# Cross-attention of one transformer layer: the small matmul groups of a batch pair gathered in three places, turned probabilities in two PSUM banks

## The chip, the cores and the metric

The kernel runs on one core of one Trainium2 chip. The metric is the device time of one execution in microseconds (us). The kernel before has a median of 2796.24 us over three runs (2794.45 to 2796.63).

In the profile, PE is the matmul engine (TensorE), PEld its weight loads, DVE the vector engine, ACT the scalar engine, POOL the GpSimd engine and SP the queue that issues the DMAs.

## The reference, cut to what matters

The whole program is a cross-attention, a differential self-attention and a two-expert feed-forward network with a shared expert, each with a layer norm before it and a residual after it. The change touches the cross-attention alone:

```python
# x: 64 batches of 32 query rows of 512; ctx: 64 batches of 257 context rows of 512; 16 heads of 32
q = (layernorm(x) @ Wq.T); k = ctx @ Wk.T; v = ctx @ Wv.T      # q and k are rotated (RoPE)
attn = softmax(q @ k.T / sqrt(32))                              # per batch and head
x = x + (attn @ v) @ Wo.T
```

All of it is in float32. The large products keep that precision by splitting each factor into a high and a low part and adding three products.

## The kernel before

Four blocks follow each other: `block_a` makes the queries, `block_b` is the rest of the cross-attention, `block_c` the self-attention, `block_d` the feed-forward network. `block_b` (line 350 on) takes the 64 batches as 32 pairs. Each engine has its own program, written out by hand in the order in which it runs, and semaphores tie them together. There is no planner. The helper `phases` (line 408) runs `phase(p, ...)` for pairs 0 and 1, then loops over 14 double turns of an even and an odd pair (`u` = 1 to 14), then runs pairs 30 and 31. `par` is 0 for an even pair and 1 for an odd one.

In the phase of pair p, PE does two kinds of work. The large one is the eight projections of the next pair, p + 1: four for the keys, m = 0 to 3, then four for the values, m = 4 to 7. Each is 12 matmuls of 128x512 (`three_pass`, line 89) into one of two PSUM banks. The small one is the attention of pair p, in groups that stand between the projections ("slot" m is what stands just ahead of projection m):

- `score(p, b)`: 16 matmuls (32 records in the trace) on 32x32 tiles into the four banks `scores_b`, for batch b of the pair.
- `turn(p, b, half)`: four transposes of probabilities into one bank, `turned_b`. ACT copies them to `probs_t` (`probs_out`, line 492) before the bank is used again.
- `attend(p, b)`: 32 matmuls (64 records) of values and probabilities into one bank, `heads_b`.
- `output(u - 1)`: 12 matmuls of 128x512 once in two pairs, into the bank of `turned_b`, in the phase of an even pair. DVE adds the result to x (`add_output`, line 696) and signals `x_added`.

Slot 0 holds the first score, slot 1 the output, slot 2 the second score, slots 3 and 4 the two turns of batch 0, slot 5 the first attend and a turn, slot 6 a turn, slot 7 the second attend.

Around this, DVE takes the maxima of the scores (L657, L659), and ACT the exponentials (L484). DVE also turns the key projections into rotated keys: it multiplies with the cosines (L645), shuffles the halves (L648), and adds the sine part (L638) that POOL has multiplied (L455). After the last key sum come `last_rows` (L665 to L679, the context row 257 and the sums of the softmax) and `heads_out` (L686, L689). ACT and POOL split the context of pair p + 2 into its parts (L479 on ACT, L448 on POOL); POOL's four splits come after its four sine products.

Of the kernel before, what the change touches and what calls it, by code (L numbers as in the profile page):

```python
# [29 lines left out]
P = 128  # L30
# [3 lines left out]
TQ = 32  # L34
# [315 lines left out]
def block_b(nc, sb, pb, sem, io, x, ident, cos_k, sin_k, key_last, value_last, weights, ctx_raw, ctx_loaded):  # L350
# [24 lines left out]
    heads_hi, heads_lo = sb("heads_hi", [P, RG, P], F32R), sb("heads_lo", [P, RG, P], F32R)  # L375
    proj = [pb(f"proj_b{i}", [P, D]) for i in range(2)]
    scores = pb("scores_b", [P, RG, 512])
    turned = pb("turned_b", [P, 2, 2, P])
    heads = pb("heads_b", [P, RG, 4, TQ])

    q_loaded = [sem(f"q_loaded{i}") for i in range(2)]
    ctx_hi_ready = sem("ctx_hi_ready")
# [35 lines left out]
    with nc.Block() as block:  # L418
# [51 lines left out]
        @block.scalar  # L470
        def _(act):
            def value_out(r, m, par):
                act.wait_ge(proj_done, 8 * r + KT + m + 1)
                act.activation(values[par][:, m, :], proj[m % 2][:, :], ACT.Copy).then_inc(v_ready, 1)  # L474

            def split_hi(r, k, par, count):
                if k == 0:
                    act.wait_ge(ctx_loaded[par], 16 * count)
                act.activation(ctx_hi[par][:, k, :], ctx_raw[par][:, k, :], ACT.Copy).then_inc(ctx_hi_ready, 1)  # L479

            def exps(p, b):
                act.wait_ge(neg_max_ready, 2 * p + b + 1)
                for r in range(RG):
                    ins = act.activation(probs[b][:, r, :], scores[:, r, 0:TK], ACT.Exp, bias=neg_max[:, b, r:r + 1], scale=X_SCALE,  # L484
                                         accum_out=row_sum[:, b, r:r + 1])
                ins.then_inc(exp_done, 1)

            def probs_out(p, b, half):
                act.wait_ge(t_done, 4 * p + 2 * b + half + 1)
                if b or not isinstance(p, int) or p > 0:  # L490
                    act.wait_ge(pv_done, 2 * p + b)
                act.activation(probs_t[:, 2 * half:2 * half + 2, :, :], turned[:, :, :, :], ACT.Copy).then_inc(pt_ready, 1)

            for r in range(2):
                for k in range(KT):
                    split_hi(r, k, r, 1)
            for m in range(3):
                value_out(0, m, 0)

            def phase(p, par, projects, splits, u, first=False):  # L500
                value_out(p, 3, par)
                exps(p, 0)
                if splits:
                    for k in range(KT):
                        split_hi(p + 2, k, par, u + 2)
                exps(p, 1)
                probs_out(p, 0, 0)
                probs_out(p, 0, 1)
                if projects:
                    value_out(p + 1, 0, 1 - par)  # L510
                probs_out(p, 1, 0)
                if projects:
                    value_out(p + 1, 1, 1 - par)
                probs_out(p, 1, 1)
                if projects:
                    value_out(p + 1, 2, 1 - par)
                if par:
                    act.wait_ge(heads_ready, p + 1)
                    act.activation(heads_hi[:, :, :], heads_t[:, :, :], ACT.Copy).then_inc(heads_hi_ready, 1)

            phases(act, phase)

        @block.tensor
        def _(pe):
# [36 lines left out]
            def turn(p, b, half):  # L561
                if half == 0 and b == 0:
                    pe.wait_ge(exp_done, 2 * p + 1)
                    if not isinstance(p, int) or p > 0:
                        pe.wait_ge(pt_ready, 4 * p)
                elif half == 0:
                    pe.wait_ge(exp_done, 2 * p + 2)
                    pe.wait_ge(pt_ready, 4 * p + 2)
                else:
                    pe.wait_ge(pt_ready, 4 * p + 2 * b + 1)  # L570
                for r in range(2):
                    for c in range(2):
                        mm = pe.transpose(turned[:, r, c, :], probs[b][:, 2 * half + r, c * P:(c + 1) * P], ident[:, :])
                mm.then_inc(t_done, 1)

            def attend(p, b, par):
                if b == 0:
                    pe.wait_ge(v_ready, 4 * p + 4)
                    if not isinstance(p, int) or p >= 2:
                        pe.wait_ge(main_ready, p - 1)  # L580
                pe.wait_ge(pt_ready, 4 * p + 2 * b + 2)
                for r in range(RG):
                    for c in range(2):
                        for t in range(KT):
                            cols = slice(r * P + t * X_HEAD, r * P + (t + 1) * X_HEAD)
                            mm = pe.matmul(heads[t * X_HEAD:(t + 1) * X_HEAD, r, 2 * par + b, :], values[par][:, 2 * b + c, cols],
                                           probs_t[:, r, c, t * TQ:(t + 1) * TQ], start=(c == 0), stop=(c == 1),
                                           tile_position=(0, t * TQ))
                mm.then_inc(pv_done, 1)

            def output(v):

                pe.wait_ge(heads_hi_ready, v + 1)
                pe.wait_ge(heads_lo_ready, v + 1)
                pe.wait_ge(pt_ready, 8 * v + 8)
                three_pass(pe, turned[:, :, :, :].rearrange("p a b q -> p (a b q)"),
                           [((heads_hi[:, k, :], heads_lo[:, k, :]), (wo[0][:, k, :], wo[1][:, k, :])) for k in range(KT)])\
                    .then_inc(wo_done, 1)

# [1 line left out]
                project(0, m, 0)  # L601

            def phase(p, par, projects, splits, u, first=False):
                score(p, 0, par, u + 1)
                for slot in range(8):
                    if slot == 1 and par == 0 and not first:
                        output(u - 1)
                    if slot == 2:
                        score(p, 1, par, u + 1)
                    if slot == 3:  # L610
                        if par == 0 and not first:
                            pe.wait_ge(x_added, u)
# [12 lines left out]

            phases(pe, phase)
            output(PAIRS // 2 - 1)

        @block.vector
        def _(dve):  # L630
# [52 lines left out]
            def heads_out(p, par):  # L683
                dve.wait_ge(pv_done, 2 * p + 2)
                dve.wait_ge(last_ready, 3 * p + 3)
                dve.tensor_tensor(heads_main[:, :, :, :], heads[:, :, 2 * par:2 * par + 2, :], inv_t[:, :, :, :], ALU.mult)\  # L686
                    .then_inc(main_ready, 1)
                dve.wait_ge(main_ready, p + 1)
                dve.tensor_tensor(heads_t[:, :, par * 2 * TQ:(par + 1) * 2 * TQ],  # L689
                                  heads_main[:, :, :, :].rearrange("p r b q -> p r (b q)"),  # L690
                                  last_part[:, :, :, :].rearrange("p r b q -> p r (b q)"), ALU.add).then_inc(heads_ready, 1)

            def add_output(v):
                dve.wait_ge(wo_done, v + 1)
                row = x[:, bass.ds(v, 1), :].rearrange("p a d -> p (a d)")
                dve.tensor_tensor(row, turned[:, :, :, :].rearrange("p a b q -> p (a b q)"), row, ALU.add).then_inc(x_added, 1)

            for t in range(KT):
                key_tile(0, t, 0)
            key_sum(0, 3, 0)  # L700

            def phase(p, par, projects, splits, u, first=False):
                row_maximum(p, 0)
                if projects:
                    key_tile(p + 1, 0, 1 - par)
                    if par == 0 and not first:
                        add_output(u - 1)
                    key_tile(p + 1, 1, 1 - par)
                row_maximum(p, 1)
                if projects:  # L710
                    key_tile(p + 1, 2, 1 - par)
                    key_tile(p + 1, 3, 1 - par)
                    key_sum(p + 1, 3, 1 - par)
                last_rows(p)
                heads_out(p, par)
                if par:
                    dve.wait_ge(heads_hi_ready, u + 1)
                    dve.tensor_tensor(heads_lo[:, :, :], heads_t[:, :, :], f32(heads_hi[:, :, :]), ALU.subtract)\
                        .then_inc(heads_lo_ready, 1)

            phases(dve, phase)
            add_output(PAIRS // 2 - 1)


# [1326 lines left out]
```

## Time and profile before

| | |
|---|---|
| median of three runs | 2796.24 us |
| the profiled execution's own time | 2796.64 us |
| its span (first to last instruction) | 2794.8 us |
| granted TensorE clock, mean over the span | 0.966 of full |
| PE busy | 2610.1 us, 93% |
| DVE, ACT, POOL busy | 43%, 31%, 30% |
| `block_b`, first projection to last addition to x | about 129 to 1062 us |

The span is the time from the first instruction to the last. Some 1.8 us of the execution lie around it. A busy share is the part of a stretch in which the engine ran instructions. The granted clock is 1.00 at 2.4 GHz and 0.50 at 1.2 GHz. In a row of the timeline, a number in brackets is how long the engine was idle before, and the name behind the arrow what ended that.

### The profile page before, as it was taken

The page shows a single profiled execution, that of the slowest core. Times are in us where ns is not written, and L with a number is a line of the kernel's source. Part 1 is how long each engine was busy: PE and PEld are TensorE (multiplying, and loading weights), DVE is VectorE, ACT ScalarE, POOL GpSimd, SP SyncE. Part 2 cuts the span into 40 slices and gives each one's busy share as a digit, 9 for nine tenths or more (in the row PEclk, how much of TensorE's full clock was granted, in tenths as well). Part 3 has the DMA queues.
Part 4 walks back from the last instruction along what each step waited for, and adds up shares of the span by engine and source line. Part 5 has one row for each costly group of instructions (what it writes and reads, how often), then busy time and mean ns, then how long its engine had stood idle before and what let it go on. Part 6 is the DMA issues. An engine that isn't in the chain of part 4 may idle for free. (4 is left out here: it accounts for less than half of the span.)

```text
span 2794.8 us, 49781 instructions
## 1 busy us (share of the span) xinstructions
PE 2610.1 (93%) x21072; PEld 2114.7 (76%) x21072; DVE 1208.6 (43%) x2200; ACT 853.0 (31%) x1809; POOL 829.9 (30%) x569
## 2 busy tenths in 40 slices
PE   4899999999999984999999999994889999989999
PEld 3777777777777763888888888883567888877887
DVE  5355555555555545232332323235543443442333
ACT  2133333333334332333333333332212233231110
POOL 2633434343443420011011101103433333333222
PEclk9899999999999995999999999996999999999999
DMA  4211111111111102000000000004442332342002
GB/s 172 79 35 35 38 46 34 51 34 51 34 51 34 36 3 82 10 31 24 9 31 24 30 10 31 1 1 153 159 162 91 121 126 100 116 148 68 31 0 91
DMA packets 70574, 166.28 MB, mean 59 GB/s; under 512 B 21600, under 2 KB 22112, under 8 KB 63200
## 3 DMA queue, kind: packets, MB, share of 16 engines
q1 hardware_dynamic: 61040, 109.89, 11.6%
q0 software_dynamic: 9408, 54.53, 5.6%
q8 instruction: 100, 1.64, 0.2%
q14 instruction: 26, 0.21, 0.0%
HBM read 142.91 MB, written 26.21 MB: 61 GB/s over the span
## 5 line engine op out<-in xcount | busy, mean ns | idle before, releaser
L455 POOL TENSOR_TENSOR sin_b<-sin_b,sin_k 128x512 f32<-128x512 f32 x128 | 198.8, 1554 | 524.5 <-DVE sin_b L648 524.5
L899 POOL TENSOR_TENSOR c_rms_inv<-c_mean_sq,neg_half 128x4 f32<-128x4 f32 x32 | 32.3, 1010 | 736.5 <-DVE c_mean_sq L1101 736.5
L89 PE MATMUL proj_b<-ctx_hi,wk_hi 128*128 128x512 f32 x512 | 211.4, 413 | 9.9 <-DVE ctx_lo L633 9.9
L89 PE MATMUL proj_c<-x_t_hi,w_qk_hi 128*128 128x512 f32 x512 | 207.2, 405 | 6.8 <-PEq L776 6.8
L89 PE MATMUL proj_b<-wv_hi,ctx_hi 128*128 128x512 f32 x512 | 212.0, 414 | 0.0
L927 ACT ACTIVATE qk<-proj_c 128x512 f32<-128x512 f32 x128 | 76.7, 599 | 412.2 <-PE proj_c L89 412.2
L89 PE MATMUL proj_b<-ctx_hi,wk_lo 128*128 128x512 f32 x512 | 201.9, 394 | 0.0
L89 PE MATMUL proj_c<-x_t_hi,w_qk_lo 128*128 128x512 f32 x512 | 200.7, 392 | 0.0
L89 PE MATMUL proj_c<-x_t_lo,w_qk_hi 128*128 128x512 f32 x512 | 200.7, 392 | 0.0
L89 PE MATMUL proj_b<-ctx_lo,wk_hi 128*128 128x512 f32 x512 | 200.2, 391 | 0.0
L89 PE MATMUL proj_b<-wv_lo,ctx_hi 128*128 128x512 f32 x512 | 200.1, 391 | 0.0
L89 PE MATMUL proj_b<-wv_hi,ctx_lo 128*128 128x512 f32 x512 | 199.8, 390 | 0.0
L1229 POOL TENSOR_TENSOR r_hidden_lo<-r_relu,r_hidden_hi 128x512 fp32r<-128x512 f32 (+1 forms) x80 | 122.0, 1530 | 220.5 <-ACT r_hidden_hi L1225 220.1
L484 ACT ACTIVATE probs<-scores_b,neg_max 128x257 f32<-128x257 f32 x256 | 118.2, 475 | 201.3 <-DVE neg_max L659 201.3
L448 POOL TENSOR_TENSOR ctx_lo<-ctx_raw,ctx_hi 128x512 fp32r<-128x512 f32 x124 | 175.0, 1442 | 5.7 <-ACT ctx_hi L479 5.7
L1136 DVE SCALAR_TENSOR_TENSOR x_res<-proj_c,c_rms_inv,x_res 128x512 f32<-128x512 f32 x128 | 96.0, 750 | 169.1 <-PE proj_c L89 169.1
L474 ACT ACTIVATE values<-proj_b 128x512 f32<-128x512 f32 x128 | 76.5, 597 | 288.7 <-PE proj_b L89 288.7
L1112 DVE TENSOR_TENSOR out_t_lo<-turned_c,out_t_hi 128x512 fp32r<-128x512 f32 x64 | 44.3, 692 | 256.2 <-ACT out_t_hi L943 256.2
L645 DVE TENSOR_TENSOR cos_b<-proj_b,cos_k 128x512 f32<-128x512 f32 x128 | 88.5, 691 | 151.4 <-PE proj_b L89 151.4
L89 PE MATMUL proj_c<-w_v_hi,x_t_hi 128*128 128x256 f32 x512 | 150.3, 294 | 0.0
L89 PE MATMUL proj_c<-w_v_hi,x_t_lo 128*128 128x256 f32 x512 | 144.7, 283 | 0.0
L89 PE MATMUL proj_c<-w_v_lo,x_t_hi 128*128 128x256 f32 x512 | 144.6, 283 | 0.0
(252 smaller groups left out, 6439.8 us busy)
## 6 DMA issues: line engine op xcount, KB each, us to landing
ctx_raw<-in_ctx_main_dram SPq DMA_DIRECT2D x32, 1024.0 KB, 5.6
w_qk_raw<-in_w_qk_dram SPq DMA_DIRECT2D x8, 1024.0 KB, 4.8
w_raw<-in_w_dram SPq DMA_DIRECT2D x8, 1024.0 KB, 5.0
idle_w<-in_w_dram SPq DMA_DIRECT2D x32, 256.0 KB, 3.2
x_res<-in_x_dram SPq DMA_DIRECT2D x4, 1024.0 KB, 11.8
queries_dram<-queries SPq DMA_DIRECT2D x16, 256.0 KB, 2.0
q_pair<-queries_dram SPq DMA_DIRECT2D x32, 128.0 KB, 5.3
w_v_raw<-in_w_v_dram SPq DMA_DIRECT2D x8, 512.0 KB, 4.0
```

What stands on the lines that cost most here:

```text
L89: mm = pe.matmul(out, a, b, start=start and n == 0, stop=stop and n == len(passes) - 1)
L448: gp.tensor_tensor(ctx_lo[par][:, k, :], ctx_raw[par][:, k, :], f32(ctx_hi[par][:, k, :]), ALU.subtract)\
L455: gp.tensor_tensor(part, part, sin_k[:, 0:TKM].unsqueeze(1).broadcast_to([P, 2, TKM]), ALU.mult)\
L474: act.activation(values[par][:, m, :], proj[m % 2][:, :], ACT.Copy).then_inc(v_ready, 1)
L484: ins = act.activation(probs[b][:, r, :], scores[:, r, 0:TK], ACT.Exp, bias=neg_max[:, b, r:r + 1], scale=X_SCALE, accum_out=row_sum[:, b, ...
L645: dve.tensor_tensor(cos_part[t % 2][:, :].rearrange("p (b k) -> p b k", k=TKM), proj[t % 2][:, :].rearrange("p (b k) -> p b k", k=TKM), co ...
L899: gp.tensor_tensor(rms_inv[:, :], mean_sq[:, :], neg_half[:, :], ALU.pow).then_inc(rms_ready, 1)
L927: act.activation(dst, proj[m % 2][:, :], ACT.Copy).then_inc(proj_read, 1)
L1112: dve.tensor_tensor(out_t[1][:, f, :], turned[:, :, :].rearrange("p a q -> p (a q)"), f32(out_t[0][:, f, :]), ALU.subtract).then_inc(out_l ...
L1136: dve.scalar_tensor_tensor(x[:, g * GT + s, :], proj[s % 2][:, :], rms_inv[:, s:s + 1], x[:, g * GT + s, :], ALU.mult, ALU.add).then_inc(x ...
L1229: gp.tensor_tensor(self.split[i][1][:, m, 0:width], self.relu[m % 2][:, 0:width], f32(self.split[i][0][:, m, 0:width]), ALU.subtract)\
```

## The change

The second attend of a pair moves behind all eight projections, to the head of the next pair's phase, and stands there just before that pair's first score. The two turns of a batch become one group of eight transposes. Batch 0's stands right behind the second score, ahead of projection 2; batch 1's right behind the first attend, ahead of projection 5. So small groups stand in three places. The output moves from slot 1 to slot 4.

For the eight transposes `turned` gets two banks. `heads` loses its own bank and becomes the last 128 columns of each of the four score banks. So `attend` also waits for the exponentials that read those banks, and DVE's scaling of the heads (`heads_scaled`) waits for the next score to be finished and stands ahead of the row maximum.

On DVE `add_output` moves from behind the first key tile to the end of the phase, behind `last_rows`. PE's wait for `x_added` moves from the turn of slot 3 to the attend of slot 5. The low part of the heads (`heads_rest`) moves to behind the first key tile of the next phase. On ACT the high part (`heads_split`) moves behind the first exponentials, and the copies of batch 0's turned probabilities move ahead of the second exponentials.

```diff
-    turned = pb("turned_b", [P, 2, 2, P])
-    heads = pb("heads_b", [P, RG, 4, TQ])
+    heads = scores[:, :, 512 - 4 * TQ:512].rearrange("p r (b q) -> p r b q", q=TQ)
+    turned = pb("turned_b", [P, RG, 2, P])
...
# ACT, phase
                 exps(p, 0)
+                if par == 0 and not first:
+                    heads_split(u - 1)
                 if splits:
                     for k in range(KT):
                         split_hi(p + 2, k, par, u + 2)
-                exps(p, 1)
                 probs_out(p, 0, 0)
                 probs_out(p, 0, 1)
+                exps(p, 1)
...
# PE, attend
                 pe.wait_ge(pt_ready, 4 * p + 2 * b + 2)
+                pe.wait_ge(exp_done, 2 * p + 2)
...
# PE, phase
+                if par or not first:
+                    attend(p - 1, 1, 1 - par)
                 score(p, 0, par, u + 1)
                 for slot in range(8):
-                    if slot == 1 and par == 0 and not first:
-                        output(u - 1)
                     if slot == 2:
                         score(p, 1, par, u + 1)
-                    if slot == 3:
+                        turn(p, 0)
+                    if slot == 4 and par == 0 and not first:
+                        output(u - 1, 4 * p + 2)
+                    if slot == 5:
                         if par == 0 and not first:
                             pe.wait_ge(x_added, u)
-                        turn(p, 0, 0)
-                    if slot == 4:
-                        turn(p, 0, 1)
-                    if slot == 5:
                         attend(p, 0, par)
-                        turn(p, 1, 0)
-                    if slot == 6:
-                        turn(p, 1, 1)
-                    if slot == 7:
-                        attend(p, 1, par)
+                        turn(p, 1)
                     if projects:
                         project(p + 1, slot, 1 - par)
...
# DVE, phase
+                if par or not first:
+                    dve.wait_ge(s_done, 2 * p + 1)
+                    heads_scaled(p - 1, 1 - par)
                 row_maximum(p, 0)
+                if par or not first:
+                    heads_out(p - 1, 1 - par)
...
-                    if par == 0 and not first:
-                        add_output(u - 1)
...
                 last_rows(p)
-                heads_out(p, par)
...
+                if par == 0 and not first:
+                    add_output(u - 1)
```

PE in the phase of an even pair of the loop, before, from slot 3 to slot 5. `probs0` and `probs1` are the probabilities of the pair's two batches.

```order
L573 MATMUL turned_b<-ident,probs0 128x128 [waits pt_ready,exp_done,b_x_added]
L573 MATMUL turned_b<-ident,probs0 128x128 x3
L534 REGISTER_ALU
L89 MATMUL proj_b1<-ctx_hi1,wk_hi 128x512 [waits k_read]
...
L573 MATMUL turned_b<-ident,probs0 128x128 [waits pt_ready]
...
L89 MATMUL proj_b0<-wv_hi,ctx_hi1 128x512 [waits k_read]
...
L586 MATMUL heads_b<-probs_t,values0 32x32 [waits pt_ready]
L586 MATMUL heads_b<-probs_t,values0 32x32 x31
```

And now, in the same phase, from slot 4 to behind slot 5.

```order
L89 MATMUL turned_b<-wo_hi,heads_hi 128x512 [waits pt_ready]
...
L89 MATMUL proj_b0<-wv_hi,ctx_hi1 128x512 [waits k_read]
...
L581 REGISTER_ALU [waits b_main_ready,pt_ready,v_ready,b_x_added]
L586 MATMUL scores_b<-probs_t,values0 32x32 [waits exp_done]
L586 MATMUL scores_b<-probs_t,values0 32x32 x31
L571 MATMUL turned_b<-ident,probs1 128x128 [waits pt_ready,exp_done]
L571 MATMUL turned_b<-ident,probs1 128x128 x7
L89 MATMUL proj_b1<-wv_hi,ctx_hi1 128x512 [waits k_read]
```

The wait for `b_x_added` stood two projections behind the output; it now stands one projection behind it.

DVE in the same phase, before: the first two key tiles.

```order
L645 TENSOR_TENSOR cos_b0<-proj_b0,cos_k 128x512 [waits proj_done]
L648 STREAM_SHUFFLE sin_b0<-proj_b0 128x512
L650 ISA
L650 COPY keys1<-key_last 128x8
L696 ISA [waits b_wo_done]
L696 TENSOR_TENSOR x_res<-turned_b,x_res 128x512
L644 REGISTER_ALU [waits k_ready]
L645 TENSOR_TENSOR cos_b1<-proj_b1,cos_k 128x512 [waits proj_done]
```

And now, at the end of the same phase, where the next phase's first work follows.

```order
L634 TENSOR_TENSOR keys1<-cos_b1,sin_b1 128x2x256 [waits k_sin]
L661 RECIPROCAL row_inv<-row_sum 128x4 [waits exp_done]
...
L671 STREAM_TRANSPOSE p_last_t<-p_last 128x256 [waits b_last_ready]
...
L675 TENSOR_TENSOR last_part<-p_last_t,value_last 128x256
L700 ISA [waits b_wo_done]
L700 TENSOR_TENSOR x_res<-turned_b,x_res 128x512
L708 REGISTER_ALU
L681 REGISTER_ALU [waits pv_done,s_done]
L682 TENSOR_TENSOR heads_main<-scores_b,inv_t 128x256 [waits b_last_ready]
```

The addition to x now comes after all four key tiles and `last_rows`.

## Rows read from the trace of the kernel before

**Rows 1.** Busy us by stretch: PE, PEld, DVE, ACT, POOL; then PEclk, DMA, GB/s.
```profile
400.00:600.00 200.00, 200.00 (x2172) 155.34 (x2171) 110.71 (x222) 75.83 (x200) 84.45 (x58) 1.00 0.14 41
```

**Rows 2.** PE's timeline, an even pair's phase: start, duration (us), engine, line.
```profile
496.75 0.39 PE L89 MATMUL proj_b<-ctx_hi,wk_lo 128*128 128x512 f32 x1
...
502.19 0.39 PE L89 MATMUL proj_b<-ctx_hi,wk_lo 128*128 128x512 f32 x1
502.51 0.72 PE L557 MATMUL scores_b<-keys,q_pair 32*32 32x257 f32 x32
503.16 0.50 PE L89 MATMUL proj_b<-ctx_hi,wk_hi 128*128 128x512 f32 x1
503.49 0.39 PE L89 MATMUL proj_b<-ctx_lo,wk_hi 128*128 128x512 f32 x1
```

**Rows 3.** PE's timeline: around a turn, a projection's end, around both attends.
```profile
505.76 0.39 PE L89 MATMUL proj_b<-ctx_hi,wk_lo 128*128 128x512 f32 x1
506.34 0.48 PE L89 MATMUL proj_b<-ctx_hi,wk_hi 128*128 128x512 f32 x1
...
508.97 0.40 PE L89 MATMUL proj_b<-ctx_hi,wk_lo 128*128 128x512 f32 x1
...
512.16 0.39 PE L89 MATMUL proj_b<-wv_hi,ctx_lo 128*128 128x512 f32 x1
...
513.59 0.48 PE L89 MATMUL proj_b<-wv_hi,ctx_hi 128*128 128x512 f32 x1
...
519.40 0.39 PE L89 MATMUL proj_b<-wv_hi,ctx_lo 128*128 128x512 f32 x1
...
520.41 0.51 PE L89 MATMUL proj_b<-wv_hi,ctx_hi 128*128 128x512 f32 x1
```

**Rows 4.** DVE's timeline: fourth key tile, last key sum, last_rows' end, scaling.
```profile
509.41 0.69 DVE L645 TENSOR_TENSOR cos_b<-proj_b,cos_k 128x512 f32<-128x512 f32 x1 [1.29 <-PE proj_b L89]
...
512.51 1.75 DVE L638 TENSOR_TENSOR keys<-cos_b,sin_b 128x512 f32<-128x512 f32 x1 [1.18 <-POOL sin_b L455]
...
516.33 0.63 DVE L679 TENSOR_TENSOR last_part<-p_last_t,value_last 128x256 f32<-128x256 f32 x1
...
520.61 0.42 DVE L686 TENSOR_TENSOR heads_main<-heads_b,inv_t 128x256 f32<-128x256 f32 x1 [3.66 <-PE heads_b L586]
```

**Rows 5.** POOL's timeline: the four splits of the context.
```profile
512.44 5.67 POOL L448 TENSOR_TENSOR ctx_lo<-ctx_raw,ctx_hi 128x512 fp32r<-128x512 f32 x4
```

**Rows 6.** Instructions on x from 150 to 1040 us: durations are ns, least/median/most.
```profile
L696 DVE TENSOR_TENSOR x_res<-turned_b,x_res x15: 690/692/692, 214.6 to 1013.7; 128x512 f32 x14, 128x512 f32<-128x512 f32 x1
```

**Rows 7.** DVE in pair 30's phase, where POOL splits nothing: the same chain.
```profile
1023.24 0.69 DVE L645 TENSOR_TENSOR cos_b<-proj_b,cos_k 128x512 f32<-128x512 f32 x1 [1.29 <-PE proj_b L89]
...
1028.17 0.42 DVE L679 TENSOR_TENSOR last_part<-p_last_t,value_last 128x256 f32<-128x256 f32 x1
```

**Rows 8.** DVE beside POOL at 78 us: a DVE operation with one PSUM input.
```profile
78.13 1.29 POOL L255 TENSOR_TENSOR queries<-cos_part,sin_part 128x512 f32<-128x512 f32 x1
...
78.64 1.29 DVE L173 TENSOR_TENSOR xt_lo<-n_turned,xt_hi 128x512 fp32r<-128x512 f32 x2 [0.78 <-ACT xt_hi L168]
```

**Rows 9.** Timeline: an odd pair's two scores, ACT's last exponential between them.
```profile
523.34 0.71 PE L557 MATMUL scores_b<-keys,q_pair 32*32 32x257 f32 x32
...
527.44 0.21 ACT L484 ACTIVATION_READ_ACCUMULATOR probs<-scores_b,neg_max 128x1 f32 x1
...
529.67 0.72 PE L557 MATMUL scores_b<-keys,q_pair 32*32 32x257 f32 x32
```

**Rows 10.** PE's timeline: first matmuls after two idle stretches, in block_d.
```profile
1999.69 0.50 PE L89 MATMUL s_hid_ps<-x_t_hi,w_hi 128*128 128x512 f32 x1 [2.31 <-DVE s_relu L1220]
...
2520.58 0.77 PE L89 MATMUL s_hid_ps<-x_t_hi,w_hi 128*128 128x512 f32 x1 [3.08 <-PEq L1729]
```

**Rows 11.** Busy us by stretch, as Rows 1, around and behind those two.
```profile
1997.40:2005.00 7.60, 5.31 (x23) 4.42 (x24) 6.44 (x15) 2.96 (x3) 6.18 (x5) 1.00 0.71 234
...
2520.60:2524.00 3.40, 3.40 (x8) 2.73 (x9) 0.17 (x1) 0.00 (x0) 0.73 (x1) 0.51 0.90 330
```

More of the change, by code:

```diff
@@ L491, in probs_out, with heads_split @@
                     act.wait_ge(pv_done, 2 * p + b)
-                act.activation(probs_t[:, 2 * half:2 * half + 2, :, :], turned[:, :, :, :], ACT.Copy).then_inc(pt_ready, 1)
+                rows = slice(2 * half, 2 * half + 2)
+                act.activation(probs_t[:, rows, :, :], turned[:, rows, :, :], ACT.Copy).then_inc(pt_ready, 1)
+            def heads_split(v):
+                act.wait_ge(heads_ready, 2 * v + 2)
+                act.activation(heads_hi[:, :, :], heads_t[:, :, :], ACT.Copy).then_inc(heads_hi_ready, 1)
             for r in range(2):
@@ L511, in phase @@
                 probs_out(p, 1, 0)
+                probs_out(p, 1, 1)
                 if projects:
                     value_out(p + 1, 1, 1 - par)
-                probs_out(p, 1, 1)
-                if projects:
                     value_out(p + 1, 2, 1 - par)
-                if par:
-                    act.wait_ge(heads_ready, p + 1)
-                    act.activation(heads_hi[:, :, :], heads_t[:, :, :], ACT.Copy).then_inc(heads_hi_ready, 1)
             phases(act, phase)
+            heads_split(PAIRS // 2 - 1)
         @block.tensor
@@ L559, in score, with turn @@
                 mm.then_inc(s_done, 1)
[L561 to L571, printed above, removed]
+            def turn(p, b):
+                pe.wait_ge(exp_done, 2 * p + b + 1)
+                if b or not isinstance(p, int) or p > 0:
+                    pe.wait_ge(pt_ready, 4 * p + 2 * b)
+                for r in range(RG):
                     for c in range(2):
-                        mm = pe.transpose(turned[:, r, c, :], probs[b][:, 2 * half + r, c * P:(c + 1) * P], ident[:, :])
-                mm.then_inc(t_done, 1)
+                        mm = pe.transpose(turned[:, r, c, :], probs[b][:, r, c * P:(c + 1) * P], ident[:, :])
+                    if r % 2:
+                        mm.then_inc(t_done, 1)
             def attend(p, b, par):
@@ L585, in attend, with output @@
                             cols = slice(r * P + t * X_HEAD, r * P + (t + 1) * X_HEAD)
-                            mm = pe.matmul(heads[t * X_HEAD:(t + 1) * X_HEAD, r, 2 * par + b, :], values[par][:, 2 * b + c, cols],
-                                           probs_t[:, r, c, t * TQ:(t + 1) * TQ], start=(c == 0), stop=(c == 1),
+                            mm = pe.matmul(heads[t * X_HEAD:(t + 1) * X_HEAD, r, 2 * par + b, :],
+                                           values[par][:, 2 * b + c, cols], probs_t[:, r, c, t * TQ:(t + 1) * TQ], start=(c == 0), stop=(c == 1),
                                            tile_position=(0, t * TQ))
                 mm.then_inc(pv_done, 1)
-            def output(v):
+            def output(v, turned_read):
                 pe.wait_ge(heads_hi_ready, v + 1)
                 pe.wait_ge(heads_lo_ready, v + 1)
-                pe.wait_ge(pt_ready, 8 * v + 8)
-                three_pass(pe, turned[:, :, :, :].rearrange("p a b q -> p (a b q)"),
+                pe.wait_ge(pt_ready, turned_read)
+                three_pass(pe, turned[:, 0:2, :, :].rearrange("p a b q -> p (a b q)"),
                            [((heads_hi[:, k, :], heads_lo[:, k, :]), (wo[0][:, k, :], wo[1][:, k, :])) for k in range(KT)])\
@@ L626, in _ @@
             phases(pe, phase)
-            output(PAIRS // 2 - 1)
+            attend(PAIRS - 1, 1, 1)
+            output(PAIRS // 2 - 1, 4 * PAIRS)
         @block.vector
@@ L681, in last_rows, with heads_scaled, heads_out @@
                     .then_inc(last_ready, 1)
-            def heads_out(p, par):
+            def heads_scaled(p, par):
                 dve.wait_ge(pv_done, 2 * p + 2)
                 dve.wait_ge(last_ready, 3 * p + 3)
-                dve.tensor_tensor(heads_main[:, :, :, :], heads[:, :, 2 * par:2 * par + 2, :], inv_t[:, :, :, :], ALU.mult)\
+                dve.tensor_tensor(heads_main[:, :, :, :], heads[:, :, 2 * par:2 * par + 2, :],
+                                  inv_t[:, :, :, :], ALU.mult)\
                     .then_inc(main_ready, 1)
+            def heads_out(p, par):
                 dve.wait_ge(main_ready, p + 1)
@@ L691, in heads_out, with heads_rest @@
                                   last_part[:, :, :, :].rearrange("p r b q -> p r (b q)"), ALU.add).then_inc(heads_ready, 1)
+            def heads_rest(v):
+                dve.wait_ge(heads_hi_ready, v + 1)
+                dve.tensor_tensor(heads_lo[:, :, :], heads_t[:, :, :], f32(heads_hi[:, :, :]), ALU.subtract)\
+                    .then_inc(heads_lo_ready, 1)
             def add_output(v):
@@ L695, in add_output @@
                 row = x[:, bass.ds(v, 1), :].rearrange("p a d -> p (a d)")
-                dve.tensor_tensor(row, turned[:, :, :, :].rearrange("p a b q -> p (a b q)"), row, ALU.add).then_inc(x_added, 1)
+                dve.tensor_tensor(row, turned[:, 0:2, :, :].rearrange("p a b q -> p (a b q)"), row, ALU.add).then_inc(x_added, 1)
             for t in range(KT):
@@ L702, in phase @@
             def phase(p, par, projects, splits, u, first=False):
+                if par or not first:
+                    dve.wait_ge(s_done, 2 * p + 1)
+                    heads_scaled(p - 1, 1 - par)
                 row_maximum(p, 0)
+                if par or not first:
+                    heads_out(p - 1, 1 - par)
                 if projects:
-                    key_tile(p + 1, 0, 1 - par)
-                    if par == 0 and not first:
-                        add_output(u - 1)
-                    key_tile(p + 1, 1, 1 - par)
+                    for t in range(2):
+                        key_tile(p + 1, t, 1 - par)
+                        if t == 0 and par == 0 and not first:
+                            heads_rest(u - 1)
                 row_maximum(p, 1)
                 if projects:
-                    key_tile(p + 1, 2, 1 - par)
-                    key_tile(p + 1, 3, 1 - par)
+                    for t in range(2, KT):
+                        key_tile(p + 1, t, 1 - par)
                     key_sum(p + 1, 3, 1 - par)
                 last_rows(p)
-                heads_out(p, par)
[L716 to L719, printed above, removed]
+                if par == 0 and not first:
+                    add_output(u - 1)
             phases(dve, phase)
+            heads_scaled(PAIRS - 1, 1)
+            heads_out(PAIRS - 1, 1)
+            heads_rest(PAIRS // 2 - 1)
             add_output(PAIRS // 2 - 1)
```

## The prediction

> **What bounds the kernel now.** I read the busy time by stretch first. In the middle of the cross-attention PE is busy for 200.00 us of 200.00 at a granted clock of 1.00 (2.4 GHz), with DVE at 110.71, ACT at 75.83 and POOL at 84.45 [rows 1]. So PE sets the time there: what PE saves or idles goes one to one into the end, and work on another engine costs only where PE comes to wait for it. Next I read PE's timeline through one even pair's phase, to see what each small group costs between two projections, and where PE's waits could bite. Then the timelines of DVE and POOL at the same place, because the change moves an addition there that PE waits for.
>
> **The small groups.** In a projection the matmuls start 0.227 us apart (503.49 to 505.76, ten steps [rows 2, 3]). A group's price is what it puts between the last matmul before it and the first behind it beyond that step, plus about 0.10 because the first step of the next projection is 0.33 and not 0.23 (503.16 to 503.49 [rows 2]). So:
> - a score: 503.16 - 502.19 - 0.23 + 0.10 = 0.84 us [rows 2]
> - a turn of four: 506.34 - 505.76 - 0.23 + 0.10 = 0.45 us [rows 3]
> - an attend alone: 520.41 - 519.40 - 0.23 + 0.10 = 0.88 us
> - attend with a turn behind it: 513.59 - 512.16 - 0.23 + 0.10 = 1.30 us [rows 3]
>
> Apart, the last two kinds would be 0.88 + 0.45 = 1.33; together they are 1.30. The one join that before already has saves 0.03, about 0.05 with rounding. The change removes no matmul. It makes four more joins a pair (attend with score, score with turn, two turns twice). By that nearest row they save 4 x 0.05 = 0.20 us a pair, and 31 pairs give 6 us. The upper end: each join saves the whole 0.10 step behind the first group, and attend with score also the 0.09 by which a group starts late after a projection (502.51 - 502.19 is 0.32, not 0.23 [rows 2]). That is 0.49 a pair, 15 us. The lower end is below nothing, since the score behind an attend has its register work ahead of it and no queued projection to hide that: estimated at 0.2 us lost a pair, as much as I take for the gain, +6 us. I take 6 us saved, the joined row's own value.
>
> The Trainium skill, "TensorEngine Tiling (Array Packing)", section "Key Properties", says that changing the tiling mode drains TensorE. Counting by it, a pair before goes to a small tiling and back four times, eight changes; now attend to score is one change where there were two, so seven. By that rule one join of the four pays, up to the 0.19 of its entry and exit, 6 us in all, and joined turns pay nothing. No row here shows attend directly ahead of a score.
>
> **The wait for x_added.** This is the term that decides. In the phases of even pairs with an output (u = 1 to 15), PE now issues: fourth key projection, output, fifth projection, and then attend, which waits for x_added. From the last matmul of a projection over the output and one more projection to the group behind them takes 502.51 - 496.75 = 5.76 us in the trace [rows 2]. So attend could start 5.76 us after the last matmul of the fourth projection has started.
>
> DVE is to signal x_added after the fourth key tile, the last key sum, `last_rows` and the addition itself. The last matmul of the fourth projection starts at 508.97 [rows 3]. DVE begins that key tile at 509.41, 0.44 later, and ends `last_rows` at 516.33 + 0.63 = 516.96 [rows 4], 7.55 after its start. The order of DVE in that stretch is the same now. The addition takes 0.69 [rows 6]. With 0.04 between the two and an estimated 0.1 until PE starts (DVE's answer to a finished instruction is of that size), attend starts 0.44 + 7.55 + 0.04 + 0.69 + 0.1 = 8.8 us after that matmul. PE idles 8.8 - 5.8 = 3.0 us. Behind the waiting attend stand the turn of batch 1 and projections 5 to 7; nothing on PE can pass it.
>
> Why the chain is that long: the last key sum takes 1.75 us, since POOL starts its splits at 512.44, just ahead of it [rows 4, 5]. In pair 30's phase, where POOL splits nothing, the chain from the key tile to the end of `last_rows` is 1028.17 + 0.42 - 1023.24 = 5.35 us [rows 7], so there the idle is only 3.0 - 2.2 = 0.8. That makes 14 x 3.0 + 0.8 = 43 us. Before, DVE added the output behind the first key tile, and PE asked for x_added two projections later, so it never waited.
>
> Could the addition itself be held by POOL, as the key sum is? It reads one operand from PSUM. At 78 us two DVE operations of that kind and size take 1.29 together while POOL works for 1.29 [rows 8]: not held. The Trainium skill, "GPSIMD Engine Reference", section "8. Key points", says GpSimd contends with DVE instructions that have two SBUF inputs or a two-port mode; by that rule too the addition is free, the key sum is not, and the trace agrees (1.75). If it were held like the key sum (1.75 - 0.69 = 1.06), 14 x 1.06 = 15 us would come on top.
>
> **The clock.** A gap of 3.0 us on PE occurs nowhere in this block now. In the last block, after 2.31 us of idle PE the clock stayed at 1.00; after 3.08 us it stood at 0.51 for the next 3.4 us [rows 10, 11]. Each such fall costs half of 3.4 us, 1.7. Our gap lies between the two, near the upper. With 14 gaps the ends are 0 and 24 us; I take half, 12 us.
>
> **Edits costed at nothing.** The second score waits for the first exponentials. In the trace these end at 527.44 + 0.21 = 527.65, 4.3 us after the first score starts at 523.34, and the second starts at 529.67, 6.3 after [rows 9]. The scaling of the heads, now ahead of the row maximum, adds 0.42 [rows 4]. So 1.5 us of cover is left; beyond it each us would cost 31. Attend's new wait for the second exponentials has three projections of cover, over 8 us, against two copies and four exponentials. The reordered copies and the high part of the heads are ACT's, busy 38% [rows 1]. The last pair, which has no projections, gets an attend later and fewer hand-overs: nothing, within an attend's 0.9 us either way.
>
> **The sum**, against the profiled execution's own 2796.64: + 43 - 6 + 12 = 2846 us. The median is 0.4 lower, so against it 2845. Faster or slower than within 0.2% (5.6 us, what a measurement of this kernel can tell from no change) is not in doubt if the wait is there.
>
> **The rivals.**
> 1. *The clock never falls.* The gap is 3.0 and the one that lowered it was 3.08. Against it: only 2.31 is shown to be harmless. 2797 + 43 - 6 = 2834 us. Chance 0.2.
> 2. *The clock falls after every gap, or the addition is held as well.* 24 in place of 12 is 2858; with 15 more, 2873. For it: 3.0 is almost 3.08. Chance 0.14.
> 3. *The addition comes in time, and the kernel is faster.* Mechanism: POOL's splits start later than DVE's tail and the chain is the 5.35 of pair 30 or shorter. Then the wait is 0.8 or nothing. With 0.8 in all 15 phases and the small saving: 2797 + 12 - 6 = 2803, slower by 0.2%; with 0.8 and the joins at their best, 2797 + 12 - 15 = 2794, the same; with no wait, 2797 - 6 = 2791, or 2782 at best. It decides at a wait of 6/15 = 0.4 us, so DVE would have to be 2.6 us earlier than in the trace. Against it: POOL's order is untouched and the splits start as the fourth sine product ends. Chance 0.06.
> 4. *The joins do not do what they say*: groups keep their full price or lose 0.2 a pair, with the wait and half of the falls: 2797 + 43 + 6 + 12 = 2858. Chance 0.06.
>
> **How the numbers follow.** The forecast, 2845, has 0.54; it has its own range of 2830 to 2860 from the clock's ends and the joins. Rivals 1, 2 and 4 lie on the same side and stretch it to 2824 (no falls, joins at their best) and 2873. The range of 8 in 10 is 2824 to 2864. Slower: 0.54 + 0.2 + 0.14 + 0.06 = 0.94, less 0.03 for waits that I may have sized too long in all of them: 0.91. Rival 3 splits into 0.05 faster and 0.01 same; with those 0.03, same is 0.04.
>
> **What the new profile would show.** A row in the waits "heads by PE waited for DVE x_res", 15 times, longest about 3.0 us, some 43 in total; PE below 100% busy in 400 to 600. The addition starting right behind `last_rows`, 0.69 long. A double turn that is 2.6 to 4.3 us longer than before. Small stretches of 0.5 in the granted clock behind some of the waits. Groups: attend with score about 1.7, score with eight transposes about 1.7. I am wrong if DVE adds the output before PE has finished the fifth projection, or if PE then waits elsewhere, most likely at the second score for the exponentials.

## The result, and the profile after

The changed kernel takes 2845.47 us (median of four runs, 2842.35 to 2846.34) against 2795.34 us for the kernel before on the same chip: a ratio of 1.0177, with a 95% interval from 1.0160 to 1.0195. It is 50 us slower. The forecast was 2845 us, 49 us over the 2796.24 known when it was made.

The profiled execution took 2842.35 us, with a span of 2840.6 us and a mean granted clock of 0.961. The first view to open is the table of waits for PE, from 200 to 1100 us (who waited for whom: total us, times, longest).

```profile
PE scores_b L586 <- DVE x_res L700: 40.5, 15, 2.8
PE scores_b L561 <- ACT probs L484: 4.0, 1, 4.0
PE scores_b L586 <- ACT probs L484: 2.6, 1, 2.6
```

The first row is new. The attend of slot 5 (L586, its heads now in the banks of the scores) waits for DVE's addition to x, once in two pairs: 14 times 2.84 us, and 0.68 us in pair 30. The other two are the last pair, which has no projections; the kernel before also waits in its last pair (for ACT, 3.7 us at the second score and 4.1 at the turns). The next views are the timelines of PE, DVE and POOL at one of the 14 places. PE first:

```profile
590.17 0.39 PE L89 MATMUL proj_b<-wv_hi,ctx_lo 128*128 128x512 f32 x1
593.40 0.97 PE L586 MATMUL scores_b<-probs_t,values 128*32 128x32 f32 x64 [2.84 <-DVE x_res L700]
594.30 1.97 PE L571 MATMUL turned_b<-ident,probs 128*128 128x128 f32 x8
595.92 0.78 PE L89 MATMUL proj_b<-wv_hi,ctx_hi 128*128 128x512 f32 x1
```

DVE in the same stretch, the rows that answer to [rows 4] and [rows 6]:

```profile
588.26 1.77 DVE L634 TENSOR_TENSOR keys<-cos_b,sin_b 128x512 f32<-128x512 f32 x1 [1.19 <-POOL sin_b L455]
589.95 0.23 DVE L661 RECIPROCAL row_inv<-row_sum 128x4 f32<-128x4 f32 x2
590.21 1.04 DVE L665 TENSOR_TENSOR p_last<-probs,row_inv 128x4 f32<-128x4 f32 x2
...
592.08 0.59 DVE L675 TENSOR_TENSOR last_part<-p_last_t,value_last 128x256 f32<-128x256 f32 x1
592.59 0.68 DVE L700 TENSOR_TENSOR x_res<-turned_b,x_res 128x512 f32 x1
```

And POOL's splits, which answer to [rows 5]:

```profile
588.18 5.61 POOL L448 TENSOR_TENSOR ctx_lo<-ctx_raw,ctx_hi 128x512 fp32r<-128x512 f32 x4
```

DVE runs without a pause from the last key sum to the end of the addition at 593.27, and PE starts 0.13 later. The key sum takes 1.77 us beside POOL, the two p_last products 1.04, the addition itself 0.68 with POOL still at work.

Now the clock. Busy time by stretch (columns as in [rows 1]): inside the wait, right behind it, and from 200 to 1040 us as a whole.

```profile
590.60:593.40 2.80, 0.00 (x1) 0.01 (x1) 2.53 (x6) 0.59 (x1) 2.80 (x3) 1.00 0.00 0
593.60:597.00 3.40, 3.40 (x75) 3.14 (x63) 0.00 (x0) 1.19 (x2) 0.19 (x1) 0.50 0.52 137
200.00:1040.00 840.00, 797.11 (x8560) 632.09 (x8560) 434.34 (x851) 298.46 (x786) 321.79 (x219) 0.98 0.13 38
```

Behind 12 of the 14 waits the clock stood at 0.50 for 3.4 us; behind the other two it stayed at 1.00. One of these two is the wait of 531 to 533.85:

```profile
533.00:537.00 4.00, 3.15 (x79) 2.85 (x80) 0.72 (x2) 1.09 (x2) 1.26 (x1) 1.00 0.35 81
```

Three consecutive additions show what a double turn of the loop costs with and without such a fall.

```profile
533.05 0.68 DVE L700 TENSOR_TENSOR x_res<-turned_b,x_res 128x512 f32 x1
592.59 0.68 DVE L700 TENSOR_TENSOR x_res<-turned_b,x_res 128x512 f32 x1
653.63 0.68 DVE L700 TENSOR_TENSOR x_res<-turned_b,x_res 128x512 f32 x1
```

From 533.05 to 592.59 is 59.54 us: the wait at 531 had no fall behind it. From 592.59 to 653.63 is 61.04, with the fall at 593.6; the other double turns with a fall are 61.06 to 61.29, so a fall costs 1.5 to 1.8 us, 1.6 on average. In the kernel before, a double turn takes 57.08:

```profile
614.19 0.69 DVE L696 TENSOR_TENSOR x_res<-turned_b,x_res 128x512 f32 x1 [1.44 <-PE turned_b L89]
671.29 0.69 DVE L696 TENSOR_TENSOR x_res<-turned_b,x_res 128x512 f32 x1 [1.44 <-PE turned_b L89]
```

(57.10 here, within 0.02 of the others but the last, 56.95.) What the wait alone costs shows where no fall lies behind it:

```profile
530.62 0.39 PE L89 MATMUL proj_b<-wv_hi,ctx_lo 128*128 128x512 f32 x1
533.85 0.76 PE L586 MATMUL scores_b<-probs_t,values 128*32 128x32 f32 x64 [2.84 <-DVE x_res L700]
534.54 1.09 PE L571 MATMUL turned_b<-ident,probs 128*128 128x128 f32 x8
535.39 0.48 PE L89 MATMUL proj_b<-wv_hi,ctx_hi 128*128 128x512 f32 x1
```

The group's price, taken as in the forecast, is 535.39 - 530.62 - 0.23 + 0.10 = 4.64 us, against 1.73 for the same group in odd pairs: the wait adds 2.91. 57.08 + 2.91 would be 59.99, and it is 59.54. So the rest of the change saves 0.45 a double turn, 0.22 a pair.

The cross-attention then adds up: 14 x 2.91 + 0.7 for the waits is 41 us, 12 x 1.6 for the clock is 19, 31 x 0.22 saved is 7. That is +53 us; from the block's first projection to its last addition the traces show 932.6 us before and 985.1 after, +52.5. The profiled executions differ by only 45.7 us, since the remaining blocks, whose code is the same, were together some 7 us shorter in that one run, the fastest of the four.

### The profile page after: what moved, and what is told of

Read it like the earlier page. It is cut to its first block and busy times, and to the rows that moved or that the text cites. A ratio compares the mean times of both kernels' runs of the same rounds, so it can differ in the third digit from the quotient of the medians.

```text
span 2840.6 us, 49829 instructions
## 1 busy us (share of the span) xinstructions
PE 2615.4 (92%) x21072; PEld 2134.1 (75%) x21072; DVE 1212.3 (43%) x2200; ACT 852.4 (30%) x1809; POOL 830.8 (29%) x569
## 5 line engine op out<-in xcount | busy, mean ns | idle before, releaser
L682 DVE TENSOR_TENSOR heads_main<-scores_b,inv_t 128x256 f32<-128x256 f32 x32 | 13.6, 424 | 310.9 <-PE scores_b L561 307.6
```

## The experiments

All start from the changed kernel. Each time is a median, and each ratio is to the kernel before on the same chip with its 95% interval.

**The addition earlier.** DVE adds the output between the fourth key tile and the last key sum.

```diff
                     for t in range(2, KT):
                         key_tile(p + 1, t, 1 - par)
+                    if par == 0 and not first:
+                        add_output(u - 1)
                     key_sum(p + 1, 3, 1 - par)
                 last_rows(p)
-                if par == 0 and not first:
-                    add_output(u - 1)
```

> The changed kernel with one edit: DVE adds the output to x between the fourth key tile and the last key sum, where it sat idle 1.2 us waiting for POOL, and not behind last_rows. Theory A (the loss is PE's wait for x_added and the clock falls behind it): the signal comes about 4 us after the last matmul of the fourth key projection starts, PE reaches attend at 5.8, so PE never waits, the clock stays at 1.00 through the loop, and the time falls by 14 x 2.9 + 0.7 + 12 x 1.5 = 60 us less the noise of other blocks, to about 2789 us, 7 below the kernel before. Rival (the loss lies in the shared banks of heads and scores or in the later attend): the time stays above 2820. Within A: if the joins are worth only what the group prices show (0.10 us a pair), 2792; if nothing, 2795.

2783.88 us, ratio 0.9960 (0.9946 to 0.9973): faster than both kernels. DVE and PE at the place, in this kernel's timeline:

```profile
561.02 0.68 DVE L634 TENSOR_TENSOR keys<-cos_b,sin_b 128x512 f32<-128x512 f32 x1
562.62 0.69 DVE L700 TENSOR_TENSOR x_res<-turned_b,x_res 128x512 f32 x1 [0.93 <-PE turned_b L89]
563.23 1.41 DVE L634 TENSOR_TENSOR keys<-cos_b,sin_b 128x512 f32<-128x512 f32 x1
...
565.10 0.76 PE L586 MATMUL scores_b<-probs_t,values 128*32 128x32 f32 x64
```

The addition ends at 563.31 in what was idle time, 1.8 us before attend starts, and attend has no idle time in front of it. There is no stretch of 0.50 in the loop and a double turn takes 56.64 us. The one edit takes back 62 us: the whole loss is the late addition and what it does to the clock. The shared banks and the late attend cost nothing that shows. It came out 5 us below the expected 2789. The loop gives the 0.44 a double turn, 7 us in all. Another 2.1 us come from the stretch between the last projection and the last addition, 22.8 us in place of 24.9 before and 25.0 in the changed kernel. Here is that stretch in the kernel before, in the changed one and in this one:

```profile
1036.78:1061.63 24.85, 12.43 (x222) 8.32 (x220) 6.61 (x15) 7.38 (x22) 0.00 (x0) 0.66 0.00 1
1087.99:1112.97 24.98, 14.40 (x286) 10.14 (x284) 7.26 (x17) 7.38 (x22) 0.00 (x0) 0.59 0.00 1
1027.58:1050.33 22.75, 12.22 (x286) 8.87 (x284) 7.27 (x17) 7.37 (x22) 0.00 (x0) 0.77 0.01 1
```

Against the changed kernel PE has the same instructions and the same four waits there (4.04, 2.6, 0.69 and 2.4 us); what differs is the granted clock, 0.77 against 0.59. So this part of the gain goes with a clock that stood higher there; that the place of the addition raised it is not shown. The rest is within what the other blocks vary.

**The addition half as late.** It stands in the middle of `last_rows`, behind the two p_last products.

```diff
-            def last_rows(p):
+            def last_rows(p, between=lambda: None):
...
                 ins.then_inc(last_ready, 1)
+                between()
                 for_rows = [P, 2 * RG, TQ]
...
-                last_rows(p)
                 if par == 0 and not first:
-                    add_output(u - 1)
+                    last_rows(p, lambda: add_output(u - 1))
+                else:
+                    last_rows(p)
```

> The changed kernel with DVE's addition in the middle of last_rows, behind the two p_last products: by the trace of the changed kernel PE's gap should be 1.4 us in place of 2.84, 14 times. Theory A with a clock that does not fall behind so short a gap: e1 + 14 x 1.45 = about 2809 us and no stretch of 0.5 in the loop. Rival (any gap brings the clock down, 1.5 us each): about 2830 us. Rival 2 (the wait is not set by where DVE adds): 2845.

2807.74 us, ratio 1.0042 (1.0027 to 1.0058). PE at the place, and the loop as a whole:

```profile
634.15 0.76 PE L586 MATMUL scores_b<-probs_t,values 128*32 128x32 f32 x64 [1.43 <-DVE x_res L701]
```
```profile
200.00:1040.00 840.00, 817.14 (x8979) 647.35 (x8977) 468.06 (x902) 309.36 (x821) 337.25 (x230) 1.00 0.13 38
```

The wait is 1.43 us, 14 times, with no fall of the clock, and a double turn takes 58.13, or 1.49 more than with the early addition. Waits of 1.43 cost about their own length; waits of 2.84 cost 1.6 more on top, 12 times in 14.

**The idle time filled.** PE repeats the output's 12 matmuls into the unused second bank of `turned` before it waits; nobody reads the product.

```diff
                         if par == 0 and not first:
+                            three_pass(pe, turned[:, 2:4, :, :].rearrange("p a b q -> p (a b q)"),
+                                       [((heads_hi[:, k, :], heads_lo[:, k, :]), (wo[0][:, k, :], wo[1][:, k, :])) for k in range(KT)])
                             pe.wait_ge(x_added, u)
```

> The changed kernel with PE's idle time filled: ahead of its wait for x_added PE repeats the 12 matmuls of the output into the unused second bank of turned, a product that nobody reads. It takes 2.7 of the 2.84 us. Theory A (12 falls of the clock cost 1.5 us each, apart from the wait): PE waits 0.1 to 0.3 us, the clock stays at 1.00 and the time falls by 18 us to about 2827. Rival (the falls in the records cost nothing, or the time is all wait): unchanged at 2845 within 2.

2830.72 us, ratio 1.0127 (1.0111 to 1.0142): 15 us faster than the changed kernel with 12 more large matmuls in each of 15 places. The rows of PE's wait and of the loop:

```profile
646.20 0.76 PE L586 MATMUL scores_b<-probs_t,values 128*32 128x32 f32 x64 [0.16 <-DVE x_res L702]
```
```profile
200.00:1040.00 840.00, 834.49 (x8873) 662.50 (x8872) 445.74 (x871) 302.96 (x800) 333.77 (x226) 1.00 0.13 38
```

The clock stays at 1.00 and a double turn takes 59.65, which is the 59.54 of a wait without a fall. So the falls are a cost of their own: the block is 16.5 us shorter, of 12 x 1.6 = 19 less 15 x 0.1 for what the filler overran. The time is 4 us above the expected 2827, which had left that out and taken 1.5 for a fall.

**The output one slot earlier**, ahead of the fourth key projection.

```diff
-                    if slot == 4 and par == 0 and not first:
+                    if slot == 3 and par == 0 and not first:
```

> The changed kernel with the output one slot earlier, in slot 3, ahead of the fourth key projection. Theory A (the wait ends with DVE's chain behind the fourth key projection, whatever the output does): the chain moves 2.7 us later against the pair's start, and nothing of PE's work lies beside it any more but one projection, so the gap grows from 2.84 to about 5.6 us and the time by 15 x 2.7 = 41 us plus two or more falls of the clock, to about 2888. Rival (PE waits because the output is finished too late): the gap shrinks by 2.7 us to nothing and the time falls below 2800.

2903.34 us, ratio 1.0388 (1.0371 to 1.0405). PE and DVE at the place, and the clock behind it:

```profile
617.08 0.68 DVE L700 TENSOR_TENSOR x_res<-turned_b,x_res 128x512 f32 x1
...
617.89 1.08 PE L586 MATMUL scores_b<-probs_t,values 128*32 128x32 f32 x64 [5.50 <-DVE x_res L700]
```
```profile
618.00:625.60 7.60, 7.60 (x88) 6.51 (x89) 0.00 (x0) 1.74 (x3) 0.28 (x1) 0.62 0.54 155
```

The wait grew from 2.84 to 5.50 us, as only the chain behind the fourth key projection predicts; a wait for the output's own end would have gone. The time is 15 us above my expectation. The wait is as expected, but I had counted on a few more falls of the old size. All 14 waits now have one, and each lasts 6.8 us. The one at this place begins at 616.9, 1.0 us before the wait ends, so that 5.8 us of it are in the row above. It costs 2.6 us a double turn: 64.82 between two additions, against 59.54 + 2.7.

**POOL's splits later.** In even phases POOL splits the context only once x_added is signalled.

```diff
                 if splits:
+                    if par == 0 and not first:
+                        gp.wait_ge(x_added, u)
                     split_lo(p + 2, par)
```

> The changed kernel with POOL's four splits of the context in even phases started only once x_added is signalled, so that POOL is idle while DVE does the last key sum, last_rows and the addition. Theory A (2.2 us of the chain are DVE held up by POOL): key sum 0.69 and not 1.75 us, the gap of PE about 0.7 us as in the phase of pair 30, no fall of the clock, time about 2789 + 15 x 0.75 = 2800 us. Rival (the operations are slow there for another reason): the gap stays at 2.8 us and the time at 2845. Rival 2 (the later splits are missed elsewhere, at the next pair's projections): a new wait of PE, and above 2800.

2799.43 us, ratio 1.0015 (1.0005 to 1.0025). DVE's chain, with POOL idle until 627.39:

```profile
624.26 0.69 DVE L636 TENSOR_TENSOR keys<-cos_b,sin_b 128x512 f32<-128x512 f32 x1 [1.18 <-POOL sin_b L455]
624.87 0.24 DVE L663 RECIPROCAL row_inv<-row_sum 128x4 f32<-128x4 f32 x2
625.14 0.24 DVE L667 TENSOR_TENSOR p_last<-probs,row_inv 128x4 f32<-128x4 f32 x2
...
626.19 0.43 DVE L677 TENSOR_TENSOR last_part<-p_last_t,value_last 128x256 f32<-128x256 f32 x1
626.53 0.68 DVE L702 TENSOR_TENSOR x_res<-turned_b,x_res 128x512 f32 x1
```
```profile
627.35 0.76 PE L588 MATMUL scores_b<-probs_t,values 128*32 128x32 f32 x64 [0.79 <-DVE x_res L702]
```

The key sum takes 0.69 in place of 1.77 us, the two products 0.24 in place of 1.04, `last_part` 0.43 in place of 0.59, and the addition 0.68 as before. The wait is 0.79. So 2 of its 2.84 us were POOL holding up DVE operations on SBUF, and the forecast's reading of pair 30 [rows 7] held. PE has no new wait, so the later splits are not missed.

**Three of the four joins undone, then each kind alone.** With the early addition kept, the turns become groups of four again (slots 2, 3, 5, 6), and the second attend stands in slot 7. The first kernel has both edits, the second only the turns, the third only the attend.

```diff
# the turns
                         score(p, 1, par, u + 1)
-                        turn(p, 0)
+                        turn(p, 0, 0)
+                    if slot == 3:
+                        turn(p, 0, 1)
...
                         attend(p, 0, par)
-                        turn(p, 1)
+                        turn(p, 1, 0)
+                    if slot == 6:
+                        turn(p, 1, 1)
# the attend
-                if par or not first:
-                    attend(p - 1, 1, 1 - par)
                 score(p, 0, par, u + 1)
...
+                    if slot == 7:
+                        attend(p, 1, par)
```

> The early addition as in e1, and three of the four new joins of small groups undone: the turns are groups of four again (slots 2, 3, 5, 6) and the second attend stands in slot 7, apart from the next score. Theory A (a pair saves 0.22 us by four joins): three undone give back some 0.16 x 31 = 5 us over e1, so about 2794. Rival (what the loop gains over the kernel before comes from the layout or from DVE's new order, not from joins): the same as e1 within 1 us.

> The early addition as in e1, with only the two joins of turns undone: groups of four transposes in slots 2, 3, 5 and 6, the second attend still joined with the next score. A double turn of the loop is 56.64 us in e1 and 57.05 or 56.95 in e6. Theory J1 (the gain of the joins is one of interruptions: each projection behind a group runs some 0.05 to 0.1 us behind an even pace, whatever the group): two of the three interruptions return, double turn about 56.9. Theory J2 (a join pays only where the tile shape changes once less, attend to score): 56.65 as in e1.

> The early addition as in e1, with only the second attend moved back to slot 7, apart from the next score; the turns stay in eights. Theory J1: one interruption a pair returns, double turn about 56.75. Theory J2 (only this join pays): 57.0, all that e6 lost.

2791.33 us (ratio 0.9988, 0.9979 to 0.9997), 2790.11 (0.9983, 0.9973 to 0.9992) and 2787.03 (0.9972, 0.9961 to 0.9984), against 2783.88 with all joins. Two successive additions of each in that order:

```profile
622.95 0.69 DVE L704 TENSOR_TENSOR x_res<-turned_b,x_res 128x512 f32 x1 [0.93 <-PE turned_b L89]
679.97 0.69 DVE L704 TENSOR_TENSOR x_res<-turned_b,x_res 128x512 f32 x1 [0.93 <-PE turned_b L89]
```
```profile
621.98 0.69 DVE L705 TENSOR_TENSOR x_res<-turned_b,x_res 128x512 f32 x1 [0.93 <-PE turned_b L89]
678.87 0.69 DVE L705 TENSOR_TENSOR x_res<-turned_b,x_res 128x512 f32 x1 [0.93 <-PE turned_b L89]
```
```profile
620.00 0.69 DVE L699 TENSOR_TENSOR x_res<-turned_b,x_res 128x512 f32 x1 [0.94 <-PE turned_b L89]
676.68 0.69 DVE L699 TENSOR_TENSOR x_res<-turned_b,x_res 128x512 f32 x1 [0.93 <-PE turned_b L89]
```

Double turns of 57.02, 56.89 and 56.68 us, against 56.64 with all joins. Splitting the four groups of eight transposes costs 0.25 a double turn, 0.06 for each; moving the attend away from the score costs 0.04, 0.02 a pair. So three of the four joins bring 0.38 of the 0.44 that a double turn gained, and the rival of the first of these kernels (layout or order of DVE) is left with 0.06 at most, shared with the fourth join. The join that changes shape once less pays least, so a change of shape saved is not what the gain comes from. The turns came out as the theory of interruptions said (56.9); for the attend neither theory had it, 56.75 and 57.0 against 56.68. What makes one saved interruption worth more than another is not shown, nor why the three together cost 0.38 and apart 0.29. The medians differ by more than the loops: the stretch behind the last projection is 22.8, 24.4 and 23.3 us in the three traces, at a granted clock of 0.70, 0.65 and 0.71.

## Why the prediction was right, point by point

- **The wait for x_added: right.** Forecast 3.0 us in 14 phases and 0.8 in pair 30; the profile has 2.84 and 0.68, and the group costs 2.91 more. The forecast of 43 us is 41. The early addition takes the wait away, the half-late one halves it, and the earlier output lengthens it by 2.66 us, the projection that PE no longer does beside the chain.
- **Why the chain is long: right.** POOL's splits hold the last key sum and the p_last products; without them the wait is 0.79 us. The Trainium skill, "GPSIMD Engine Reference", section "8. Key points", names contention with DVE instructions that have two SBUF inputs or a two-port mode, and the traces agree: 1.77 against 0.69 us for the key sum, and 0.68 either way for the addition, which reads one operand from PSUM.
- **The clock: right in kind, wrong in number.** This is the term that was mis-sized. I took half of 14 falls at 1.7 us, 12 us; there were 12 falls at 1.6, 19 us. I had two idle stretches to go by, 2.31 without a fall and 3.08 with one [rows 10, 11], expected a gap of 3.0 and put it at an even chance. At 2.84 it came out nearer the upper. Why 12 of 14 equal waits had a fall and two had none is not shown.
- **The joins: total right, make-up wrong.** Forecast 0.20 us a pair and 6 us, measured 0.22 and 7. But I took every join as worth the same 0.05, and attend with score as the one that could give most. It gives 0.02, and splitting a group of eight turns costs 0.06. The groups' own prices show less than half of it: attend with score 1.72 on average against 0.88 + 0.84 apart, score with eight transposes 1.68 against 0.84 + 2 x 0.455, attend with eight transposes 1.73 against 1.30 + 0.455, together 0.10 a pair before rounding. The other 0.12 are not in a group's price as I took it; part of it is that a projection behind a turn runs some 0.03 us behind an even pace (2.30 us for ten steps in place of 2.27). The Trainium skill, "TensorEngine Tiling (Array Packing)", section "Key Properties", says that changing the tiling mode drains TensorE. By the forecast's reading of that rule only attend with score would pay, up to 0.19; the runs show 0.02 there, and 0.06 for a join of transposes that saves no change.
- **The edits costed at nothing: right.** No new wait stands at the second score or at attend's wait for the exponentials; the table of waits has none in the loop. The stretch behind the last projection is 25.0 us against 24.9 before, within my 0.9 either way, though at a lower clock, 0.59 against 0.66. At 0.77, with the early addition, the same work takes 22.8: that the end came out even is in part luck.
- **The rivals.** The clock never falling (2834) needed 0 falls and there were 12. A fall behind each (2858) was closer in mechanism than in its time, as 12 of 14 came. The addition held by POOL did not happen. The kernel faster needed a wait under 0.4 us, and the experiment with the early addition shows that kernel. The joins that lose (2858) needed a loss of 0.2 us a pair, and a pair gained 0.22.

The total hit 2845 closer than its terms did, and that part is luck: errors of opposite sign nearly cancelled. The block grew by 52.5 us where I had 49: the clock was 7 too small, the wait 2 too large and the joins 1 too small. The medians differ by 50.1, with the other blocks' variation in them.

## What to carry to other kernels

When an engine that is always busy gets a wait moved closer to the work that it waits for, follow the signalling engine's own queue to the signal, operation by operation, with the durations that these have at that place, contention included; here one addition, moved to the end of a chain that lasts 7.5 us from the fourth key tile on, on an engine 55% busy, cost 60 us. Put such a short consumer into a gap that its engine already has: with the same addition in idle time ahead of the last key sum, the rest of the change makes the kernel 0.4% faster than before. In this kernel a wait of PE cost its own length at 1.43 us, and more where the clock fell behind it; two samples on either side bound that cost, but do not say where between them one stands.

## What the runs showed of the hardware

- Behind PE's idle stretches in this loop the granted clock behaved so: 1.43 us, no fall in 14; 2.84 us, a fall to 0.50 for 3.4 us in 12 of 14; 5.50 us, a fall for 6.8 us in 14 of 14, which began inside the wait. A fall of 3.4 us cost 1.6 on average, one of 6.8 us 2.6.
- The same last pair took 25.0 us at a granted clock of 0.59 and 22.8 at 0.77, with the same instructions and waits of PE.
- Work that nobody reads can pay: 12 extra matmuls of 128x512 in the idle time kept the clock at 1.00 and made the kernel 15 us faster.
- Beside POOL, two DVE products of 128x4 elements took 1.04 us in place of 0.24. The addition of 128x512 with one operand in PSUM took 0.68 either way.
